# AdaLN block with causal attention and a quantised feed-forward: masks written during the convolution, a longer ring of banks, gates spread by DMA

## The diff under test

Four things change together. The masks of the first unit are written while the convolution's last products wait for weights, and the masks of the later units go into functions of their own, ahead of the transpositions that precede the scores; for that, GpSimd makes the mask before it adds weights, and the query and key tiles use banks 2 to 6 as a ring, since banks 0 and 1 are taken. The two gates are no longer spread by TensorE: SyncE stores the gate's columns to DRAM, waits for that, and loads them back broadcast to all partitions, in the order (p d), so that its readers go through them with a stride of four elements. The first gate's round trip stands in SyncE's program ahead of the last weight load, that of the second gate's weights. GpSimd's product of the bias with the gate moves behind normalise(4), the second gate ahead of statistic_columns(0), and VectorE's last dot product of the second gate ahead of the first residual.

```diff
-        ga_rows = sb("ga_rows", [P, D])
+        gate_rows = sb("gate_rows", [P, 2, D])
+        gate_line = nc.dram_tensor("gate_line", (2, P, DT), F32, kind="Internal").ap()
...
+        QK_BANK = [(2, 4, 6, 3, 5, 2, 2, 4), (3, 5, 2, 4, 6, 3, 3, 5)]
         def qk_bank(j, m):
-            return bank[(0, 2, 0, 2, 4, 2, 2, 4)[j] + m]
+            return bank[QK_BANK[m][j]]
...
+        def by_tile(rows):
+            return rows.rearrange("q (d p) -> q d p", p=P)
+        def gates_of(g, tiles=slice(0, DT)):
+            return gate_rows[:, g, :].rearrange("q (p d) -> q d p", d=DT)[:, tiles, :]
... SyncE, behind the load of wo_w
+            def spread_gate(g, done):
+                sp.wait_ge(done, 1)
+                sp.dma_start(gate_line[g], gates[:, g, :]).then_inc(gate_out[g], 16)
+                sp.wait_ge(gate_out[g], 16)
+                sp.dma_start(gate_rows[:, g, :], gate_line[g:g + 1].rearrange("o p d -> o (p d)").to_broadcast((P, D))).then_inc(gate_in[g], 16)
+            spread_gate(0, gate_done)
             load_late(GATE2)
+            spread_gate(1, gate2_done)
... GpSimd
+            causal_mask()
             for m in range(3):
                 weight_sums(m)
-            causal_mask()
...
             def gate_projection():
-                pool.wait_ge(ga_done, 1)
+                pool.wait_ge(gate_in[0], 16)
                 pool.wait_ge(pw_in, 16)
-                nc.gpsimd.tensor_tensor(pw_gated[:, :], ga_rows[:, :], pw_raw[:, :], ALU.mult).then_inc(pwg_done, 1)
+                nc.gpsimd.tensor_tensor(by_tile(pw_gated[:, :]), gates_of(0), by_tile(pw_raw[:, :]), ALU.mult).then_inc(pwg_done, 1)
...
             normalise(1)
             gate_projection()
-            gate_bias()
             normalise(2)
             normalise(3)
             fold_scales()
             normalise(4)
+            gate_bias()
             normalise(5)
...
             fold_parts()
+            second_gate()
             statistic_columns(0)
-            second_gate()
             statistic_columns(1)
... ScalarE
-            act.wait_ge(ga_ready, 1)
-            nc.scalar.copy(ga_rows[:, :], bank[GA_BANK][:, :]).then_inc(ga_done, 1)
... VectorE
-                dve.wait_ge(gb_ready, 1)
-                nc.vector.tensor_tensor(gy[:, b, ns], y16[:, b, ns], bank[GB_BANK][:, ns], ALU.mult).then_inc(gy_done, 1)
+                dve.wait_ge(gate_in[1], 16)
+                nc.vector.tensor_tensor(by_tile(gy[:, b, ns]), by_tile(y16[:, b, ns]), gates_of(1, slice(ns.start // P, ns.stop // P)), ALU.mult).then_inc(gy_done, 1)
...
             late_dot(GATE2, 2)
+            late_dot(GATE2, 3)
             residual(0)
             norm2_statistics(0)
             low_columns(0, range(DT))
-            late_dot(GATE2, 3)
... TensorE
             summed_products(2, 0)
+            pe.wait_ge(mask_done, 3)
+            for w in range(2):
+                mask_product(w)
             pe.wait_ge(cw2_in[1], 16)
...
             def scores(u):
-                for half in range(2):
-                    nc.tensor.matmul(s_bank(2 * u + half)[:, :], ident_b[:, :], mask[:, :, :].rearrange("p h k -> p (h k)"),
-                                     start=True, stop=False, skip_group_check=True)
...
-            pe.wait_ge(v_done, 4)
-            pe.wait_ge(gate_done, 1)
-            rows_of(gates[:, 0, :], bank[GA_BANK]).then_inc(ga_ready, 1)
+            masks(1)
             pe.wait_ge(q_done, JT)
             transpose_probs(0)
             scores(1)
             transpose_probs(1)
+            masks(2)
             scores(2)
-            pe.wait_ge(ga_done, 1)
             outputs(0)
             transpose_probs(2)
+            masks(3)
             scores(3)
...
             fold_product(0, 0)
-            pe.wait_ge(gate2_done, 1)
-            rows_of(gates[:, 1, :], bank[GB_BANK]).then_inc(gb_ready, 1)
             for n in range(2):
                 high_products(1, n, range(DT))
```

More of the change, by code:

```diff
@@ L167, in adaln_block @@
         last_norm_done = sem("last_norm_done")
-        ga_ready, pwg_done, pbg_done = sem("ga_ready"), sem("pwg_done"), sem("pbg_done")
-        ga_done, gb_ready = sem("ga_done"), sem("gb_ready")
+        pwg_done, pbg_done = sem("pwg_done"), sem("pbg_done")
+        gate_out, gate_in = [sem(f"gate_out{g}") for g in range(2)], [sem(f"gate_in{g}") for g in range(2)]
         st1, ag1, var1, rstd1, xn1_done = sem("st1"), sem("ag1"), sem("var1"), sem("rstd1"), sem("xn1_done")
@@ L241, in both @@
             return [slice(c.start + i, c.stop + i, c.step) if isinstance(c, slice) else slice(c + i, c + i + 1) for i in range(2)]
-        GA_BANK, GB_BANK = 6, 1
+        def by_tile(rows):
+            return rows.rearrange("q (d p) -> q d p", p=P)
+        def gates_of(g, tiles=slice(0, DT)):
+            return gate_rows[:, g, :].rearrange("q (p d) -> q d p", d=DT)[:, tiles, :]
         HALVES = [slice(0, D // 2), slice(D // 2, D)]
@@ L455, in gate_projection @@
             def gate_projection():
-                pool.wait_ge(ga_done, 1)
+                pool.wait_ge(gate_in[0], 16)
                 pool.wait_ge(pw_in, 16)
-                nc.gpsimd.tensor_tensor(pw_gated[:, :], ga_rows[:, :], pw_raw[:, :], ALU.mult).then_inc(pwg_done, 1)
+                nc.gpsimd.tensor_tensor(by_tile(pw_gated[:, :]), gates_of(0), by_tile(pw_raw[:, :]), ALU.mult).then_inc(pwg_done, 1)
             def gate_bias():
                 pool.wait_ge(pb_in, 16)
-                nc.gpsimd.tensor_tensor(pb_rows[:, :], ga_rows[:, :], pb_rows[:, :], ALU.mult).then_inc(pbg_done, 1)
+                nc.gpsimd.tensor_tensor(by_tile(pb_rows[:, :]), gates_of(0), by_tile(pb_rows[:, :]), ALU.mult).then_inc(pbg_done, 1)
             def residual_bias(b):
@@ L1020, in summed_products, with mask_product @@
                 return conv_product(d, PLUS, m)
+            def mask_product(w):
+                nc.tensor.matmul(s_bank(w)[:, :], ident_b[:, :], mask[:, :, :].rearrange("p h k -> p (h k)"),
+                                 start=True, stop=False, skip_group_check=True)
             pe.wait_ge(cw2_in[0], 16)
@@ L1048, in qk_tile @@
                     pe.wait_ge(c_done[m], 2)
-                if j in (2, 3, 6):
-                    before = j - 2 if j < 4 else 5
+                elif j == 2:
                     if m == 0:
-                        pe.wait_ge(q_done, before + 1)
+                        pe.wait_ge(c_done[2], 2)
                     else:
-                        key_tile_free(before)
+                        pe.wait_ge(q_done, 1)
+                elif j in (3, 4):
+                    if m == 0:
+                        key_tile_free(j - 3)
+                    else:
+                        pe.wait_ge(q_done, j - 1)
                 elif j == 5:
                     if m == 0:
+                        key_tile_free(2)
+                    else:
                         pe.wait_ge(q_done, 4)
+                elif j == 6:
+                    if m == 0:
+                        pe.wait_ge(q_done, 6)
                     else:
-                        key_tile_free(3)
+                        key_tile_free(5)
                 elif j == 7:
@@ L1072, in values @@
                     pe.wait_ge(c_done[2], 2)
+                    key_tile_free(4)
                 elif i == 1:
+                    key_tile_free(3)
+                elif i == 2:
                     pe.wait_ge(q_done, 5)
-                elif i == 2:
-                    key_tile_free(4)
                 elif i == 3:
@@ L1080, in values, with masks @@
                 nc.tensor.matmul(bank[V_BANK[i]][:, :], c[:, 2, ts], w_qkv[:, 2, ns], start=True, stop=True).then_inc(v_ready, 1)
+            def masks(u):
+                if u == 1:
+                    pe.wait_ge(q_done, 7)
+                    key_tile_free(6)
+                else:
+                    pe.wait_ge(exp_done, 2 * u - 2)
+                for half in range(2):
+                    mask_product(2 * u + half)
             def scores(u):
                 jb = HB * (u % 2)
-                if u == 0:
-                    pe.wait_ge(mask_done, 3)
                 if u < 2:
@@ L1089, in scores @@
                     pe.wait_ge(k_dve_done, len([j for j in K_ON_DVE if j < jb + HB]))
-                else:
-                    pe.wait_ge(exp_done, 2 * u - 2)
-                for half in range(2):
-                    nc.tensor.matmul(s_bank(2 * u + half)[:, :], ident_b[:, :], mask[:, :, :].rearrange("p h k -> p (h k)"),
-                                     start=True, stop=False, skip_group_check=True)
                 for n in range(HB):
```

## What the kernel has to compute

```python
mod = (silu(c) @ wmod).reshape(2, 6, 1, 512)
sa, ca, ga, sb, cb, gb = (mod[:, i] for i in range(6))
ga = (2 * (ga >= 0) - 1) * maximum(abs(ga), 0.25)      # gates: one vector of 512 per batch
gb = (2 * (gb >= 0) - 1) * maximum(abs(gb), 0.25)
h = layernorm(x) * (1 + ca) + sa
x = x + ga * attn(h)
h = layernorm(x) * (1 + cb) + sb
x = x + gb * ffn(h)          # float16 result of h @ (weight * scales).T

def attn(h):                 # blocks of 128 rows, 16 heads of 64
    q, k, v = split(conv1d(h, conv_w, 3 taps) + conv_b, 3)     # 128 columns each
    qh, kh, vh = q @ wq + bq, k @ wk + bk, v @ wv + bv          # 16 x 64 each
    p = softmax(where(causal, (qh / 8) @ kh.T, -1e9))
    o = (p @ vh) @ wo + bo                                      # 128 columns
    return o @ proj_w + proj_b                                  # 512 columns
```

## The kernel as it stood

| what | value |
|---|---|
| time, median of 2 runs | 71.5 us (71.37 to 71.62) |
| profiled execution, its own time | 71.8 us |
| its span, slowest core (the other cores) | 70.0 us (68.5 to 69.2) |
| TensorE matmul busy | 62.4 us (89%) |
| VectorE busy | 50.9 us (73%) |
| ScalarE busy | 42.3 us (60%) |
| GpSimd busy | 34.8 us (50%) |
| DMA moved | 12.96 MB, mean 185 GB/s |

### Its profile

One profiled execution on the slowest core, in us unless ns is written; L12 is line 12 of the kernel. 1 busy time (PEld: TensorE's weight loads), 2 busy tenths in 40 slices (PEclk: granted clock), 3 DMA queues, 4 the chain that ended last, 5 costly groups with the idle time before them and its releaser, 6 DMA issues.

```text
span 70.0 us, 1440 instructions; the slowest of 8 cores (68.5 to 70.0 us)
## 1 busy us (share of the span) xinstructions
PE 62.4 (89%) x431; PEld 46.3 (66%) x431; DVE 50.9 (73%) x151; ACT 42.3 (60%) x142; POOL 34.8 (50%) x78
## 2 busy tenths in 40 slices
PE   3999999999769999997999999299999999999900
PEld 1332578999658998765465769079878499769600
DVE  3097369998574689769826967999999598599570
ACT  0782937373557327715889969997956665264420
POOL 5885711000422950191379794983689966524000
PEclk9999999999999999999999999999999999999995
DMA  0979999999999999999999883000000000000232
GB/s 4 251 172 262 312 331 332 295 317 359 338 332 348 349 300 356 316 346 360 259 190 205 261 295 153 40 9 0 0 0 0 9 0 0 0 0 5 84 136 79
DMA packets 3757, 12.96 MB, mean 185 GB/s; under 512 B 547, under 2 KB 803, under 8 KB 3238
## 3 DMA queue, kind: packets, MB, share of 16 engines
q1 hardware_dynamic: 3456, 12.72, 57.9%
q10 hardware_dynamic: 294, 0.16, 0.9%
HBM read 12.35 MB, written 0.52 MB: 184 GB/s over the span
## 4 chain that ended last, share of the span: by engine, by line
DMA 37%; PE 30%; SPq 22%; POOL 3%; issue 2%; DVE 1%; ACT 1%
DMA pb_rows<-proj_b 37%; SPq L275 8%; PE bank L1143 5%; PE bank L1112 5%; PE bank L1130 4%; SPq L266 4%; SPq L256 4%; PE bank L1189 3%; PE bank L1182 3%; PE bank L1155 2%; POOL pb_rows L464 2%; SPq L278 2%; PE bank L1099 2%; PE bank L1169 2%; PE bank L1197 2%
## 5 line engine op out<-in xcount | busy, mean ns | idle before, releaser
L585 ACT ACTIVATE mod_area<-bank,neg_max 128x128 f32<-128x128 f32 x32 | 11.3, 377 | 1.1 <-DVE neg_max L810 1.0
L995 PE MATMUL bank<-k_area,cw 128*128 128x128 f32 x72 | 10.3, 279 | 1.0 <-DMA cw<-conv_w 0.7
L995 PEld LDWEIGHTS bank<-k_area,cw 128*128 128x128 f32 x72 | 9.1, 192 | 1.7 <-DMA cw<-conv_w 0.8
L453 POOL TENSOR_TENSOR mod_area<-mod_area,row_inv 128x512 f32<-128x512 f32 x7 | 7.2, 1041 | 4.7 <-DVE row_inv L814 4.7
L704 DVE SCALAR_TENSOR_TENSOR late_w<-late_w,bank 128x512 f32<-128x512 f32 x14 | 9.2, 674 | 0.0
L1066 PE MATMUL bank<-c,w_qkv 128*128 128x256 f32 x32 | 7.7, 383 | 0.0
L356 POOL TENSOR_TENSOR u_sum<-cw 128x256 f32<-128x256 f32 x3 | 2.2, 726 | 10.4 <-DMA cw<-conv_w 10.4
L1066 PEld LDWEIGHTS bank<-c,w_qkv 128*128 128x128 f32 x32 | 5.9, 190 | 1.8 <-issue 1.0
L954 PE MATMUL bank<-zeros 128*128 128x512 bf16 x14 | 5.9, 596 | 1.2 <-DVE zeros L717 1.2
L585 ACT ACTIVATION_READ_ACCUMULATOR mod_area<-bank,neg_max 128x1 f32 x32 | 6.9, 216 | 0.0
L704 DVE SCALAR_TENSOR_TENSOR mod_area<-mod_area,bank 128x512 f32<-128x512 f32 x8 | 5.5, 683 | 1.8 <-PE bank L947 1.7
(11 more groups left out here) (145 smaller groups left out, 144.4 us busy)
## 6 DMA issues: line engine op xcount, KB each, us to landing
late_w<-mod_late SPq DMA_DIRECT2D x4, 1024.0 KB, 25.3
mod_area<-mod SPq DMA_DIRECT2D x4, 512.0 KB, 10.7
w_qkv<-wqkv SPq DMA_DIRECT2D x3, 512.0 KB, 16.3
cw<-conv_w SPq DMA_DIRECT2D x2, 576.0 KB, 9.5
cw<-conv_w SPq DMA_DIRECT2D x3, 384.0 KB, 13.8
xr<-x SPq DMA_DIRECT2D x2, 256.0 KB, 3.2
w<-ffn_w SPq DMA_DIRECT2D x1, 512.0 KB, 17.0
wo_w<-wo SPq DMA_DIRECT2D x1, 512.0 KB, 25.7
```

The source lines that it names most:

```text
L453: nc.gpsimd.tensor_tensor(p, p, row_inv[:, w, :].unsqueeze(2).to_broadcast((P, HB, P)), ALU.mult).then_inc(norm_done, 1)
L585: ins = nc.scalar.activation(prob[:, w // 2 % 2, (w % 2) * HB + k, :], heads_of(s_bank(w))[:, k, :], ACT.Exp, bias=neg_max[:, w, k:k + 1], ...
L995: return nc.tensor.matmul(conv_part(m, i), weights, ht[:, d, i, :], start=d == 0 and i == DIRECT0, stop=d == DT - 1, skip_group_check=True)
```

## Expected

It took the kernel to wait for its load queue and GpSimd behind it, through pb_rows. The first gate's round trip starts normalise(2) 3.1 us later, less 0.58 from TensorE: +2.5, or 74.0 us, range 71.6 to 76.2.

## On the chip

Change in run time: +15.9%.

The changed kernel takes 82.59 us (median of 11 runs, 81.9 to 83.11), against 71.29 us for the kernel before (10 runs). The ratio is 1.1587, 95% interval 1.153 to 1.1644: 11.3 us slower. The profiled execution took 82.91 us, its slowest core 81.1 us, the others 79.1 to 80.3.

A forecast was written before the change was run, and what follows sets the result against it.

The forecast's parts named there:

- The small store joins a queue that drains only when the last load, wo_w, has landed: First gate, finished at 36.7 us: its store waits behind wo_w, landing at 43 to 45 us; read back issued only then.
- the 43 to 45 foreseen: Time in us at which the first gate's little store was forecast to land, behind wo_w in the load queue.
- The read back takes 2.1 to 3.2 us, as other transfers of 256 KB do: First gate's read after its store: 256 KB at idle-queue time, rows there at about 46.2 us instead of 40.
- the foreseen 47.4: Forecast start in us of normalise(2) on GpSimd, behind the 1.28 us gated projection; it started at 44.3 before.
- Behind normalise(2) TensorE's work takes as long as before, less 0.58: After normalise(2)'s +3.1 us, TensorE loses the second spreading of a gate, 0.58 us on the chain, giving +2.5.
- The second gate goes through an idle queue, is needed late, and costs nothing: Second gate's trip through DRAM: idle queue and late need, so nothing was counted for it.
- What leaves the path is worth little: pb_rows product (1.28 us, 1.05 wait) leaves normalise(2)'s front; TensorE loses gate spreadings (0.58 on chain) and early mask products (about 0.5).
- some 1.5 us on it where nothing waits for a gate: Faster case: store passes the waiting loads, rows at about 41.5, giving 70.0 us; faster by over 2% had chance 0.15.
- the wait for pb_rows: GpSimd's 1.05 us wait before the pb_rows product, ahead of normalise(2); load issued at 17.3 us, landed at 43.0.
- The load of the second gate's weights lands at about 50 us, in time: GATE2's load, now behind the first gate, lands at about 50 us, ahead of its use at 53.
- the two terms set to nothing: Second gate's trip was counted as nothing; the granted clock does not appear in the forecast's sum.

## Looking back

### Why the prediction got the direction right and the size much too small

The main cause of the 11.3 us: the first gate's way through DRAM stands in front of normalise(2) on GpSimd. Its store was issued at 36.3 us behind a queue of loads, its rows were there at 48.6, and TensorE stood still for 8.2 us, from 43.0 to 51.2. The granted clock fell in that wait, which cost another 3 us behind it. With both gates spread by TensorE again and all the rest of the change kept, the kernel took 70.87 us, 0.8% under the one before. With the second gate alone back on TensorE it took 80.46 us, so the second trip is 2.1 to 2.5 us of the loss and the first is the rest. With GpSimd's two products with the first gate moved behind normalise(6), and the transfers untouched, it took 76.5 us: 6 us came back, although the products cost TensorE new waits of 2.8 us in their new place and the second trip's cost remained.

The prediction was 74.0 us, in 71.6 to 76.2; the time is 82.59. Point by point:

- *The small store joins a queue that drains only when the last load, wo_w, has landed.* Right: wo_w landed at 41.5 us, the 2 KB store at 41.57. In the run with GpSimd's products moved, the store was issued at anything from 35.6 to 37.8 us on the eight cores and landed at 41.0 to 41.9. The Trainium skill, page "DMA: Bandwidth & Descriptors", section "Queues, rings and completion order", says that on each DMA engine descriptors are consumed in ring order; the trace agrees. The landing came earlier than the 43 to 45 foreseen.
- *The read back takes 2.1 to 3.2 us, as other transfers of 256 KB do.* This step failed first. Issue to landing was 6.97 us on the slowest core, and from issue to the waiting product 5.5 to 7.0 on the eight. It reads one line of 2 KB 128 times; from 128 different rows the interval was 3.7 to 4.2 us, while holding back the 1 MB load behind it brought only 0.5 us. Whether the one line is slow by itself, or because it had just been written, was not separated. The trace of before may have held a hint: the load of pb_rows is of the same kind, and between 35 and 39 us, before it landed at 43.0, the queue moved 166 to 211 GB/s where it had moved about 350; that pb_rows was the cause is not shown. With the strided product (1.51 us instead of 1.28) normalise(2) started at 50.1 instead of the foreseen 47.4: 2.7 us of the miss. It would have been more had the store not landed some 2.4 us before the middle of the foreseen 43 to 45; the two errors partly cancelled.
- *Behind normalise(2) TensorE's work takes as long as before, less 0.58.* This step failed by 3.4 us: 23.9 us where 20.5 was foreseen. In its 8.2 us without work the granted clock fell to 0.50, and it stayed there until about 57 us, over 5 us after work had begun again. With products of zeros put into the wait, the same stretch took 20.8 us at a clock of 1.00, and the kernel 80.9 us. The Trainium skill, page "TensorE: Matmul & The Clock Gate", section "What's actually happening", has it that the lower clock is the default and activity releases it; the trace agrees, with 0.50 at the end of the wait and 1.00 again from 57 us on. My sum counted a wait as its length only.
- *The second gate goes through an idle queue, is needed late, and costs nothing.* Failed by 2.5 us. The trip took 8.4 us (4.1 out, 4.3 back) even with no load in the way, VectorE waited 2.40 us for it, and its strided products took 1.06 us instead of 0.69. With this gate alone back on TensorE the kernel took 80.46 us. The Trainium skill, page "SBUF — State Buffer", section "Door 1: The DMA port swizzle", speaks of 16-byte lines, with a penalty for each access that crosses to a new one, and from that has a stride of four float32 as still free. The stride here is just four float32 and was not free: GpSimd's product took 1.51 us instead of 1.27, with the gate in SBUF both times. VectorE's figures point the same way, though its earlier reads were also from PSUM.
- *What leaves the path is worth little.* Right: the prediction had put some 1.5 us on it where nothing waits for a gate, and with the trips gone, but TensorE still spreading both gates (0.58 us of the chain before), the rest of the change gained 0.6 us. But that the wait for pb_rows is on the path was read from the slowest core of one profile. On the other seven cores of the same execution normalise(2) started at 42.4 to 43.1 us and not at 44.3, and six of them show no wait for pb_rows.
- *The load of the second gate's weights lands at about 50 us, in time.* Right: it landed at 51.0, and nothing waited for it.

The three parts of the miss, 2.7, 3.4 and 2.5 us, make the 8.6 us between 74.0 and 82.59. The range, up to 76.2, left no room for the two terms set to nothing, the clock and the second trip.

### What to carry to other kernels

A value that goes out to DRAM and back is two transfers in series, each behind what its queue holds. Where loads are still waiting in that queue, count the time until the last of them has landed first, and put nothing in front of the main chain that waits for the value. A wait added to TensorE costs more than its length once the granted clock falls in it (3 us more here), so the first work behind it must be priced at the lower level. Price a broadcast read from a broadcast in the same trace, not from an ordinary load of that size, and follow an "idle queue" trip to its reader with all its parts before calling it free.

### What the runs showed of the hardware that I had not expected

- The 2 KB store of 128 pieces took from 1.4 to 4.2 us in a queue without loads, by core. In the changed kernel's profile cores 1, 2, 5 and 6 stored the second gate in 1.4 us and read it back in 6.6 to 7.2; cores 0, 3, 4 and 7 took 3.6 to 4.2 and 4.3 to 4.9:

```profile
DMA to landing us min/median/max: 1.4/3.1/4.8
...
DMA to landing us min/median/max: 4.1/4.7/5.3
```

  These are the stores of core 1 and of core 7. In each pair (0 and 1, 2 and 3, and so on) one core stored fast and the other slowly, and out and back together were 8.0 to 8.6 us on all. The one line isn't needed for it: with 128 different rows read, the second store still took 1.4 and 4.4 us on cores 0 and 1, and 1.4 and 3.9 on cores 4 and 5. What makes the difference stays open.
- The clock fell within a wait of 8.2 us, and also in the one of 5.1 to 6.4 us that was left with 128 different rows read: there the stretch from 48 to 52 us has a granted clock of 0.50 to 0.54 on the eight cores.
- With GpSimd's products with the first gate moved behind normalise(6), one wait of TensorE of 1.8 us was followed by a fall to 0.50 on five of the eight cores and by none on three, though TensorE had done the same products on all of them.
